# Turning f16 parts of the weights by DMA transposes instead of f32 tiles on TensorE, in the first of two steps

### What does this kernel compute?

```python
# N = 3327 rows, D = 512; adj is 3327 x 3327, float32
R = (adj + eye) / clip(rowsum(adj + eye), 1e-12)
Z, Xf, Xa = 0, h, h                       # h = relu(layernorm(x))
for s in range(2):
    logits = (Xa @ W1) @ W2 @ (Xa @ W3).T
    A = top_p_softmax(logits, 0.9)        # keep the largest until 0.9 of the mass
    Xf = R @ Xf
    Xa = A @ Xa
    Z = Z + Xf @ U1s[s] + Xa @ U2s[s]
return x + layernorm(h + Z) * gamma + beta
```

### Which lines change?

In step 0 the weights are split into high and low f16 parts in rows, before they are turned. For `adj`, ScalarE scales a group and makes its high part and GpSimd subtracts the low part; for the attention weights ScalarE makes the high part and VectorE subtracts the low part, in three pieces (1536, 1536 and 256 columns) between the passes of the next row block's search. SyncE then turns each part by a DMA transpose from SBUF into a ring slot. TensorE no longer turns and subtracts in step 0. The logits of the row block after next are taken inside the search (`logits_of`) and not between two searches, the reciprocal of the row sums moves from VectorE to GpSimd, and `adj` is loaded in seven pieces per row block. Step 1 keeps its turning on TensorE.

```diff
+        pieces = ((0, FRONT * CHUNK), (FRONT * CHUNK, 2 * FRONT * CHUNK), (2 * FRONT * CHUNK, NP))
+        def weights_parts(n, k):
+            e = E[0][n % 2]
+            halfs = e[:, :].bitcast(f16)
+            a, b = pieces[k]
+            hi = front_hi if k == 0 else halfs[:, FRONT * CHUNK:2 * FRONT * CHUNK] if k == 1 else last_hi
+            return e[:, a:b], hi, halfs[:, 2 * a:a + b]
...
+            def turn(c):                                            # SyncE
+                s, kind, n, q = block_at(c)
+                slot, m = c % RING, len(blocks[q])
+                if kind == "R":
+                    sp.wait_ge(adj_lo_made, n * NG + q + 1)
+                else:
+                    sp.wait_ge(lo_rows, 2 * n + (1 if q < FRONT else 2))
+                if c >= RING:
+                    sp.wait_ge(used, c - RING + 1)
+                stored = stores_before(c, slot)
+                if stored:
+                    sp.wait_ge(slot_stored[slot], 16 * stored)
+                if kind == "R" and q > 0:
...
+                    sp.dma_start_transpose(ring[slot][:, 0:2 * m, :], both).then_inc(landed[slot], 16)
+                    return
...
+                sp.dma_start_transpose(ring[slot][:, 0:m, :], hi).then_inc(landed[slot], 16)
+                sp.dma_start_transpose(ring[slot][:, m:2 * m, :], lo).then_inc(landed[slot], 16)
...
+            for c in range(C0 + 16):                                # SyncE, step 0
+                for kind, n in order0:
+                    q = c - first_of(kind, n) - 2
+                    if kind == "R" and 0 <= q < NG - 1:
                         store_rt(n, q)
+                        if q > 0 and n + 1 < T:
+                            load_adj(n + 1, q - 1)
...
+                if c < C0:
+                    turn(c)
...
+            def lo_of_adj(n, q):                                    # GpSimd
+                whole, hi, lo = adj_parts_of(q)
+                pool.wait_ge(adj_hi_made, n * NG + q + 1)
+                nc.gpsimd.tensor_tensor(lo, whole, hi, ALU.subtract).then_inc(adj_lo_made, 1)
...
+            def hi_of_adj(n, q):                                    # ScalarE
+                whole, hi, _ = adj_parts_of(q)
+                if q == 0:
+                    act.wait_ge(adj_recip, n + 1)
+                nc.scalar.activation(whole, whole, ACT.Copy, scale=col["row_scale"])
+                act.drain()
+                if q > 0:
+                    act.wait_ge(adj_lo_made, n * NG + q)
+                nc.scalar.activation(hi, whole, ACT.Copy).then_inc(adj_hi_made, 1)
+            def hi_of_weights(n, k):
...
+                nc.scalar.activation(hi, whole, ACT.Copy).then_inc(hi_rows, 1)
...
+            def lo_of_weights(n, k):                                # VectorE
+                dve.wait_ge(hi_rows, 3 * n + k + 1)
+                whole, hi, lo = weights_parts(n, k)
+                low = nc.vector.tensor_tensor(lo, whole, hi, ALU.subtract)
+                if k != 1:
+                    low.then_inc(lo_rows, 1)
...
                 for k in range(PASSES[0]):                          # VectorE, search0
                     light_pass(e, k)
-                    if k == 1 and z_of is not None:
+                    if k == 0 and i >= 1:
+                        lo_of_weights(i - 1, 0)
+                    if k == 1 and i >= 1:
+                        lo_of_weights(i - 1, 1)
+                        lo_of_weights(i - 1, 2)
+                    if k == 2 and z_of is not None:
                         take_Z(0, z_of)
                 set_hi(0)
                 window(e, i % 2)
-                if adj_of is not None:
-                    adj_recip_of(adj_of)
+                if logits_of is not None:
+                    take_logits(0, logits_of)
...
-                pe.wait_ge(lo_left, c + 1)                          # TensorE, group_products
+                if s == 0:
+                    pe.wait_ge(landed[c % RING], landed_by(c % RING, c))
+                else:
+                    pe.wait_ge(lo_left, c - C0 + 1)
...
-                    turn(c)                                         # TensorE, step 0
-                if 1 <= c <= C0:
-                    take_hi(c - 1)
-                if LAG <= c < C0 + LAG:
-                    group_products(c - LAG)
+                    group_products(c)
```

More of the change, by code:

```diff
@@ L44, in build_top_p_gnn @@
     WIN, SEGS = 32, 8
+    LOGITS_AT, TURN_AT = -1, 1
+    LAG = 3
+    PASS_AT = (0, 1, 1, 2, 3, 3, 4, 4, 5, 5)
+    FRONT = 3
     blocks = [range(g * GB, min(T, (g + 1) * GB)) for g in range(NG)]
@@ L105, in build_top_p_gnn @@
         U2 = sb("U2", [P, DC, D], f32)
-        RT = [U1[:, k, :].bitcast(f16).rearrange("p (b c) -> p b c", c=2 * P) for k in range(RING)]
+        RT = [U1[:, k, :].bitcast(f16).rearrange("p (b c) -> p b c", c=P) for k in range(RING)]
         E0, E1 = sb("E0", [P, NP], f32), sb("E1", [P, NP], f32)
@@ L113, in build_top_p_gnn @@
         choice = masked[:, :].bitcast(bf16)
-        unread = sb("unread", [P, N], u8)
-        ring = [sb(f"ring{i}", [P, GB, 2 * P], f16) for i in range(RING)]
+        unread = sb("unread", [P, 3328], u8)
+        front_hi = unread[:, 0:2 * FRONT * CHUNK].bitcast(f16)
+        adj_hi, last_hi = XB[:, T - 1, 0:CHUNK], XB[:, T - 1, CHUNK:CHUNK + len(blocks[-1]) * P]
+        ring = [sb(f"ring{i}", [P, 2 * GB, P], f16) for i in range(RING)]
         XN = [sb(f"XN{i}", [P, D], f32) for i in range(2)]
@@ L154, in build_top_p_gnn @@
         var_y, root_y, tmp_y, seed_y = [more_cols[:, 16 + k:17 + k] for k in range(4)]
-        side, factor = [more_cols[:, 20 + k:21 + k] for k in range(2)]
+        side, factor, seed_r, tmp_r = [more_cols[:, k:k + 1] for k in (20, 21, 27, 28)]
         middle = [more_cols[:, 22 + k:23 + k] for k in range(LEVELS)]
@@ L181, in build_top_p_gnn @@
         t_moved, checked = sem("t_moved"), sem("checked")
+        adj_hi_made, adj_lo_made, hi_rows, lo_rows = sem("adj_hi_made"), sem("adj_lo_made"), sem("hi_rows"), sem("lo_rows")
         turned, hi_made, hi_taken = sem("turned"), sem("hi_made"), sem("hi_taken")
         lo_left, used = sem("lo_left"), sem("used")
+        landed = [sem(f"landed{i}") for i in range(RING)]
         RT_used = sem("RT_used")
         slot_stored = [sem(f"slot_stored{i}") for i in range(RING)]
-        adj_eye, adj_summed, adj_recip, adj_scaled = sem("adj_eye"), sem("adj_summed"), sem("adj_recip"), sem("adj_scaled")
+        adj_eye, adj_summed, adj_recip = sem("adj_eye"), sem("adj_summed"), sem("adj_recip")
         xnR_made, xnA_made = sem("xnR_made"), sem("xnA_made")
@@ L203, in x_number, with adj_parts_of, landed_by, wait_landed @@
             return place[kind, n] if s == 0 else NB + 2 * n + (kind == "A")
+        def adj_parts_of(q):
+            halfs = AD[:, :].bitcast(f16)
+            a, w = q * CHUNK, len(blocks[q]) * P
+            return AD[:, a:a + w], halfs[:, 2 * a - w:2 * a] if q else adj_hi, halfs[:, 2 * a:2 * a + w]
+        pieces = ((0, FRONT * CHUNK), (FRONT * CHUNK, 2 * FRONT * CHUNK), (2 * FRONT * CHUNK, NP))
[5 more added lines that the diff above has]
+            return e[:, a:b], hi, halfs[:, 2 * a:a + b]
+        def landed_by(slot, c):
+            return 16 * sum(1 if block_at(d)[1] == "R" and d % NG else 2 for d in range(slot, c + 1, RING))
+        def wait_landed(eng, c):
+            for slot in range(RING):
+                eng.wait_ge(landed[slot], landed_by(slot, c))
+        def adj_parts(n):
+            return 1 + NG * n if n < T - 1 else 1 + NG * (n - 1) + NG * (len(TAIL_PARTS) + 1)
         x_chunks = (range(0, 4), range(4, 14), range(14, T - 1))
@@ L259, in load_z, with load_adj @@
                 sp.dma_start(zt[:, :], h_plus_z[n, :, :]).then_inc(z_in, 16)
-            def load_adj(n):
-                sp.wait_ge(turned, last_of("R", n - 1) + 1)
+            def load_adj(n, q):
+                a, b = q * CHUNK, min(N, (q + 1) * CHUNK)
                 if n == T - 1:
-                    for a, b in TAIL_PARTS:
-                        sp.dma_start(AD[a:b, 0:N], adj[full + a:full + b, :]).then_inc(adj_in, 16)
-                else:
-                    sp.dma_start(AD[:, 0:N], adj[n * P:(n + 1) * P, :]).then_inc(adj_in, 16)
+                    for lo, hi in TAIL_PARTS:
+                        sp.dma_start(AD[lo:hi, a:b], adj[full + lo:full + hi, a:b]).then_inc(adj_in, 16)
+                    sp.dma_start(AD[TAIL:P, a:b], adj[0:P - TAIL, a:b]).then_inc(adj_in, 16)
+                else:
+                    sp.dma_start(AD[:, a:b], adj[n * P:(n + 1) * P, a:b]).then_inc(adj_in, 16)
@@ L269, in store_rt @@
             def store_rt(n, q):
                 c = first_of("R", n) + q
-                bl = blocks[q]
-                sp.wait_ge(lo_left, c + 1)
-                sp.dma_start(rt_dram[n, :, bl[0]:bl[-1] + 1, :], ring[c % RING][:, 0:len(bl), :]).then_inc(slot_stored[c % RING], 16)
+                m = len(blocks[q])
```

(215 more changed lines are left out.)

47 lines of the change are left out of this document (19 added, 28 removed).

### What does the profiler show before the change?

One profiled execution on the slowest core, in us unless ns is written; L12 is line 12 of the kernel. 1 busy time (PEld: TensorE's weight loads), 2 busy tenths in 40 slices (PEclk: granted clock), 3 DMA queues, 4 the chain that ended last, 5 costly groups with the idle time before them and its releaser, 6 DMA issues. The chain is left out here.

```text
span 3347.1 us, 43375 instructions
## 1 busy us (share of the span) xinstructions
PE 2895.2 (86%) x13650; PEld 1474.1 (44%) x13650; DVE 2507.8 (75%) x5234; ACT 2088.3 (62%) x3231; POOL 1033.3 (31%) x865
## 2 busy tenths in 40 slices
PE   4559995799999999999976467999999999999997
PEld 3424552355555555555532233444444444444443
DVE  4386768767676767676735888888888888888882
ACT  4434442344454545444426566999999999999961
POOL 3401211121111111121200005555546464646464
PEclk7679997899999999999988788999999999999999
DMA  5311211121222212121205011222222222222222
GB/s 187 98 44 64 98 61 47 54 98 64 83 79 73 89 67 94 64 98 64 95 30 175 22 47 58 81 92 82 91 82 89 91 82 92 91 92 80 91 86 73
DMA packets 150853, 271.38 MB, mean 81 GB/s; under 512 B 28940, under 2 KB 48908, under 8 KB 147209
## 3 DMA queue, kind: packets, MB, share of 16 engines
q1 hardware_dynamic: 150536, 267.89, 24.3%
HBM read 188.60 MB, written 79.23 MB: 80 GB/s over the span
## 5 line engine op out<-in xcount | busy, mean ns | idle before, releaser
L589 ACT ACTIVATE ring<-pT 128x512 f16<-128x512 f32 (+1 forms) x546 | 307.6, 563 | 761.2 <-PE pT L1121 760.2
L763 DVE SCALAR_TENSOR_TENSOR masked<-E,cols 128x3327 bf16<-128x3327 f32 x166 | 615.8, 3710 | 22.2 <-POOL E L444 8.0
L1135 PE MATMUL pA<-XA,ring 128*128 128x512 f16 x1352 | 517.2, 383 | 61.7 <-ACT XN L606 61.7
L1136 PE MATMUL pA<-XA,ring 128*128 128x512 f16 x1352 | 516.7, 382 | 0.0
L1137 PE MATMUL pA<-XA,ring 128*128 128x512 f16 x1352 | 516.4, 382 | 0.0
L1111 PE MATMUL pL<-K,qs 128*128 128x512 bf16 (+1 forms) x1092 | 266.0, 379 | 157.1 <-DVE E L752 125.6
L1072 PE MATMUL pZ<-U,xT 128*128 128x512 f32 x832 | 375.9, 595 | 3.5 <-DMA U<-in_L_gnn_U_dram 2.9
L431 POOL TENSOR_TENSOR xah<-XN,xah 128x512 f16<-128x512 f32 x26 | 98.0, 3768 | 840.7 <-ACT XN L606 840.7
L595 ACT ACTIVATE ring<-pT 128x512 f16<-128x512 f32 (+1 forms) x546 | 309.4, 567 | 0.0
L444 POOL TENSOR_TENSOR E<-masked,E 128x512 f32<-128x512 bf16 (+1 forms) x126 | 133.2, 1093 | 515.8 <-DVEq L1031 515.8
L1121 PE MATMUL pT<-ident,E 128*128 128x128 f32 x1144 | 179.5, 277 | 125.2 <-DVE cols L997 54.1
(11 more groups left out here) (197 smaller groups left out, 5534.5 us busy)
## 6 DMA issues: line engine op xcount, KB each, us to landing
U<-in_L_gnn_U_dram SPq DMA_DIRECT2D x54, 1024.0 KB, 5.2
AD<-in_adj_dram SPq DMA_DIRECT2D x25, 1663.5 KB, 7.3
rt_dram<-ring SPq DMA_DIRECT2D x156, 256.0 KB, 2.3
U<-rt_dram SPq DMA_DIRECT2D x156, 256.0 KB, 2.7
zt<-h_plus_z SPq DMA_DIRECT2D x52, 256.0 KB, 2.9
h_plus_z<-XN SPq DMA_DIRECT2D x26, 256.0 KB, 2.3
xa_next<-xah SPq DMA_DIRECT2D x26, 256.0 KB, 2.0
h_plus_z<-zt SPq DMA_DIRECT2D x26, 256.0 KB, 2.3
```

The lines of the kernel that those rows point to most:

```text
L589: nc.scalar.activation(ring[slot][:, 0:m, 0:P], pT[c % 2][:, 0:m, :], ACT.Copy).then_inc(hi_made, 1)
L763: nc.vector.scalar_tensor_tensor(out=choice[:, 0:N], in0=e, scalar=c["t"], in1=e, op0=ALU.is_gt, op1=ALU.mult, accum_out=c["mass"])
L1135: nc.tensor.matmul(acc[:, :], w[:, 0:P], xhi, start=(b == 0), stop=False)
L1136: nc.tensor.matmul(acc[:, :], w[:, 0:P], xlo, start=False, stop=False)
```

### What were the times without the change?

| | before |
|---|---|
| median of 3 runs | 3349.94 us (3341.32 to 3353.29) |
| the profiled execution | 3349.11 us, its span 3347.1 us |
| granted TensorE clock, mean over the span | 0.945 |
| TensorE busy | 2895.2 us (86%) |
| VectorE busy | 2507.8 us (75%) |
| ScalarE busy | 2088.3 us (62%) |
| GpSimd busy | 1033.3 us (31%) |
| DMA | 271.38 MB, mean 81 GB/s |

### What was expected?

TensorE bounds the 60 us row block; relieved, it needs 50.4 us and VectorE about 52 (60 less 8.1 plus 3.7 less 3). With disturbance and coupling 55.5 us, 26 times 4.5 saves 117 us: 3,230 us, range 3,130 to 3,400.

### Faster or slower?

The edit saved 1.7% of the run time.

The changed kernel takes 3290.16 us (median of 4 runs, 3285.56 to 3295.29) against 3351.52 us for the kernel before on the same chips; the ratio is 0.9833, with a 95% interval of 0.9813 to 0.9852. It is 61 us faster; the forecast was 120 us.

What follows compares the result with a forecast made beforehand.

Steps and rivals of the forecast that it cites:

- with its turning gone it needs 50.4 us: TensorE in step 0: without four transposes and the subtraction per group, 8.5 us less, leaving about 50.4 us per row block.
- waiting for the exponentials: VectorE in step 0: loses 8.1 us of waiting per row block, because the logits are taken inside the search before.
- its new low parts: VectorE in step 0: gains the low parts of 3328 weights, about 3.7 us per row block.
- other waits and the row-sum work: VectorE in step 0: some 3 us less per row block, bringing its sum to about 52 us.
- GpSimd's disturbance: GpSimd's seven more subtractions and VectorE's passes disturb each other, put at 2 to 5 us.
- two engines that meet at the logits: TensorE and VectorE, near 51 to 52 us and coupled by the logits, rarely reach the larger bound; 55.5 us taken.
- 26 times: Whole step that is changed: 26 times a saving of 4.5 us per row block is 117 us.
- one 128-row block takes 60 us: Start of the sum: one adjacency and one attention row block take 60 us, TensorE busy 58.85 us of it.
- The rival way to a slower time, transposes at 50 GB/s: DMA transposes take 68 us plus 13 us per row block, TensorE waits; about 3,900 us; slower 0.3, mostly for this.
- the 80 GB/s that were needed: DMA engines: 3.4 MB of transposes per row block in the 42 us left; 80 GB/s suffices.

### Why was the prediction half right?

The prediction said: TensorE sets the row block before; with its turning gone it needs 50.4 us. VectorE's row block is 60 us less 8.1 (waiting for the exponentials) plus 3.7 (its new low parts) less some 3 (other waits and the row-sum work), about 52 us. With GpSimd's disturbance and two engines that meet at the logits, 55.5 us was taken; 26 times 4.5 us is about 120 us. The measured gain is 61 us.

**The main cause of the measured outcome.** TensorE, busy 98% of a row block of 57.03 us before, is relieved of its turning (its busy time falls from 56.1 to 49.0 us per row block, where 50.4 us were forecast), but VectorE's serial work of 54.37 us per row block takes over as the bound, so only 2.66 us of the relief are seen per row block. Three runs of the changed kernel with one alteration each show both halves of this. With the removed work put back on TensorE alone, where nobody waits for its result, the row block is 56.9 us again and the time 3359 us: TensorE was the bound. With 26 matmuls per row block taken off the changed kernel's TensorE, the time is 3298 us, no better than 3290 us: TensorE isn't the bound any more. With VectorE's subtraction of the low parts cut to one column, the time is 3220 us.

**The step that failed: "less some 3 us of other waits and the row-sum work", in VectorE's sum.** No row of the kernel before named these 3 us, and they did not go: 0.48 us of row-sum work (three operations of 0.16 us), 0.26 us of waiting for `pZ` and 0.06 us of small gaps went, and the wait at the branch grew by 0.62 us. The sum, term by term, as changes of the row block in us:

| | forecast | measured |
|---|---|---|
| wait for the exponentials | -8.1 | -8.15 |
| low parts on VectorE | +3.7 | +4.31 |
| other waits and the row-sum work | -3 | -0.18 |
| GpSimd's disturbance, meeting at the logits | +2.9 | +1.36 |
| row block | -4.5 | -2.66 |

The 2.9 us are what lies between the sum (52.6 us) and the 55.5 us taken. The measured 1.36 us are 0.22 us more waiting for the logits and 1.14 us by which VectorE's other operations grew (4.97 less 4.31, plus the 0.48 that left); with GpSimd's new subtractions cut to one column the row block fell by 0.9 us. So the low parts and the 3 us cost the forecast 3.4 us, and an allowance that was 1.5 us too large gave part of it back.

**The start of the sum was wrong too: "one 128-row block takes 60 us".** It was 57.03 us. 1140 us over 19 waits are 60 us, but those 1140 us held one row block with the longer search, 113.4 us between two reciprocals of the kernel before:

```profile
490.60 0.16 DVE L997 RECIPROCAL cols<-cols 128x1 f32<-128x1 f32 x1
...
603.96 0.16 DVE L997 RECIPROCAL cols<-cols 128x1 f32<-128x1 f32 x1 [0.26 <-issue]
```

It has to be taken out first: less its excess of 56.3 us, 1083.7 us over 19 are 57.0 us. The row of busy time in a 60 us stretch looked like a confirmation, but a stretch of 60 us shows 60 us whatever the row block is. In a sum of differences the wrong start cancels, so it doesn't explain the gain that was missed; but with it VectorE seemed to have 9.4 us of other idle time per row block (60 less 42.48 less 8.1) where it had 8.0, and 8.5 after the change. That the forecast's 55.5 us came within 1.1 us of the measured 54.37 is partly luck: a start 3 us too long and 3 us of savings that did not come nearly cancel.

**"26 times" was also too simple.** Between the first and the last reciprocal of the step, 1488.27 us became 1427.38 us, 60.9 us less: the 17 ordinary row blocks give 45.2 us, the first grows by 10.7 us (42.32 to 52.97 us: its search now holds the logits of the next block and the first low parts), and the other seven give 26.4 us.

**The logits' new place had to come with the rest.** The prediction counted the 8.1 us of waiting among VectorE's savings, and they did go. Before the change VectorE's series, this wait included, was nearly as long as TensorE's: of its 57.03 us it waited only 1.2 us for TensorE's logits and `pZ`. In these runs neither half pays alone. With TensorE's removed work put back and the logits in their new place the kernel takes 3359 us. With TensorE relieved and the logits taken between two searches again it takes 3572 us, slower than the kernel before; there the exponentials cost 5.3 us per row block, and VectorE waits another 4.8 us for high parts that ScalarE makes late. So that run shows the worth of the place in this kernel, not of one wait.

**The rival way to a slower time, transposes at 50 GB/s, did not come.** Per row block the traffic rose from 4.5 to 7.9 MB (79 and 145 GB/s) and the DMA engines' busy time from 13.1 to 33.7 us (shares 0.23 and 0.62), so if the copies still take their 13.1 us, the transposes' 3.4 MB take about 20.6 us, 165 GB/s by estimate: under half of the 340 GB/s of the copies, but twice the 80 GB/s that were needed. With the low parts of the weights not turned, a quarter of the transposes, the DMA engines are busy 29.4 us per row block: 0.85 MB less for 4.3 us less, 200 GB/s by a second estimate. The time is then 3289.89 us, unchanged.

What stays open: with VectorE's subtraction of the low parts cut to one column the row block falls by 2.2 us and not by the 3.7 us of work removed. VectorE then waits 2.0 us for the logits and the weights that must have landed ahead of them, instead of 1.1 us; which engine sets that next bound wasn't tried.

### What carries over to other kernels?

Relief of a bound engine is worth no more than the distance to the next one's serial chain: write that chain as busy time plus its own waits plus gaps per repetition, in before and after, and let it sum to the repetition. A saving that no row names (here "some 3 us of other waits") counts as nothing. Take the length of a repetition between two records of an instruction that runs once in it, and look whether all repetitions in the stretch are alike before dividing. Work taken off one engine comes back as work or disturbance on others; here TensorE's busy time fell by 7.1 us, 4.3 us of new work came to the engine that was next, and the change paid only because 8.15 us of that engine's waiting were taken away in the same step.

### What did the runs show of the hardware that was not expected?

The issue of a DMA transpose holds SyncE's queue for about 1.2 us whether it turns 512 or 1024 columns: L325 turns the high and low part of a group of `adj` at once, L335 the low part of a group of weights. Timeline of the queue in the changed kernel (start, us):

```profile
1157.07 1.27 SPq L335 DMA_TRANSPOSE ring<-E  x1
...
1185.61 1.24 SPq L325 DMA_TRANSPOSE ring<-AD  x1
```

There are 22 of them per row block, 27 us of 54.4. They land a median 2.5 us (512 columns) and 3.4 us (`adj`) after the issue. They move in small packets: 17 row blocks have 248,626 packets under 512 bytes after the change and 8,688 before; that this makes them slower than the copies is not shown. The Trainium skill, in "Advanced Engine Details and Errata", section "X-Bar Transpose (TRN2)", has transpose DMAs as fast as regular DMAs; this trace doesn't agree, with 165 to 200 GB/s by the two estimates above against 340 GB/s of the copies.

TensorE's granted clock was 0.50 (1.2 GHz of 2.4) from 1161.3 to 1164.6 us, just after a pause of 4.08 us in which it waited for turned weights; its matmuls then start 0.43 us apart instead of 0.215:

```profile
1156.38 0.38 PE L1286 MATMUL pR<-XA,ring 128*128 128x512 f16 x1
1160.85 0.38 PE L1284 MATMUL pA<-XA,ring 128*128 128x512 f16 x1 [4.08 <-DMA ring<-E]
...
1162.09 0.63 PE L1285 MATMUL pA<-XA,ring 128*128 128x512 f16 x1
1162.52 0.63 PE L1286 MATMUL pA<-XA,ring 128*128 128x512 f16 x1
```

```profile
1161.30:1164.60 3.30, 3.30 (x9) 1.16 (x8) 3.22 (x3) 0.00 (x0) 0.00 (x0) 0.50 0.61 161
```

Whether that pause costs end time is not shown. With 26 matmuls per row block taken off TensorE, the mean granted clock of the stretch was 0.93 in place of 0.98, and the logits' matmuls lasted 476 ns in the mean where they last 380 ns in the changed kernel:

```profile
L1260 PE MATMUL pL<-K,qs 128*128 128x512 bf16 x289 | 92.7, 476 | 61.0 <-DVE E L899 59.2 <-issue 0.2
```

So less work for TensorE went there with a lower clock at the place where VectorE waits for it. That the clock made that run's 8 us over the changed kernel is not shown.

GpSimd and VectorE hold each other up. A subtraction of 512 columns on GpSimd took 1.16 us when it had the way free and 3.79 us beside a pass of VectorE, ending 1.0 us after that pass (at 1146.25 and 1145.23 us); timelines of both engines in the changed kernel:

```profile
1139.00 1.16 POOL L506 TENSOR_TENSOR AD<-AD 128x512 f16<-128x512 f32 x1 [6.57 <-ACT AD L698]
1142.46 3.79 POOL L506 TENSOR_TENSOR AD<-AD 128x512 f16<-128x512 f32 x1 [2.30 <-ACT AD L698]
```

```profile
1141.55 3.68 DVE L1145 SCALAR_TENSOR_TENSOR E<-E,cols 128x3327 f32<-128x3327 f32 x1 [2.33 <-issue]
...
1145.39 0.87 DVE L1082 TENSOR_TENSOR cols<-more_cols 128x1 f32<-128x1 f32 x1
```

VectorE's operation on one column, which ends with it, took 0.87 us, where its like before the change took 0.16 us. It isn't this subtraction alone: with GpSimd's subtractions of `adj` cut to one column, VectorE's operation still took 0.90 us in the mean (0.73 us in the changed kernel). The Trainium skill, in "GPSIMD Engine Reference", section "1. Specifications", gives GpSimd's SBUF interfaces as shared with VectorE, with contention when VectorE's instruction has two SBUF inputs; the trace agrees, as the pass and the operation on one column both have two.
